# Plain fp32 dot products of the receiving rows in the graph-attention stage of a four-layer graph network

## The chip, the cores and the metric

The kernel runs on one core of a Trainium2 chip. The metric is device time in microseconds (us) of one execution; lower is better. TensorE (PE in the profile, PEld its weight loads), VectorE (DVE), ScalarE (ACT), GpSimd (POOL) and the DMA queues work side by side, each in the order of its own program, and meet at semaphores.

## The reference

Four graph layers run one after the other on 10000 nodes of 512 features and 5000 edges; after each layer the node features get a residual and a layer norm. The third layer, a graph attention (GAT), is the one that the change touches. For every edge it takes the transformed row of the sending node and, per head (8 heads of 64), one number from the sending row and one from the receiving row:

```python
h = (x @ W.T).reshape(n, h_, d_)
h_src = h[src]
e_src = jnp.einsum('ehd,hd->eh', h_src, a_src)
e_dst = jnp.einsum('ehd,hd->eh', h[dst], a_dst)
e = jax.nn.leaky_relu(e_src + e_dst, NEG_SLOPE)
```

A softmax over the edges of each receiving node and a weighted sum of `h_src` follow. Of the receiving row only `e_dst` is needed, eight numbers an edge. The first layer averages neighbours, the second and fourth are attentions with queries, keys and values.

## The kernel before

The edges are sorted by receiving node and held in 40 tiles of 128 slots. The program is a row of phases with a barrier after each; `edge_products` (L1233) is the phase that makes values and scores of every edge. It runs three times: for the two attention layers (tiles `qkv_...`) and for GAT (tiles `gat_...`). The argument `dots` tells them apart; in the code `attention` is true where there are none.

GAT's setup makes the matrix of dot weights `W.T a_dst` on the chip: sixteen plain fp32 matmuls of eight columns (L1420) give `ps_d`, 128 rows by 32 columns (four chunks of eight). ScalarE copies it into `dhi` in the reduced type fp32r (L1389), VectorE writes what that dropped into `dlo` (L1352), and TensorE waits for that (L1423) before its first tile.

Then each tile of 128 edges goes through five engines:

- GpSimd gathers the 128 sending rows `xo` and the 128 receiving rows `xk` from memory by index (L1333, L1334), four buffers of each; a buffer is gathered into again once TensorE has turned both.
- TensorE turns both, four chunks each, with the identity (L1432) into `ps_t`, two buffers.
- ScalarE copies each turned tile into an fp32r tile `hi` (L1398); VectorE subtracts that from the turned tile and writes the rest to `lo` (L1359).
- TensorE makes the values (L1454, with the helper's matmul at L624): for each of four chunks three fp32r matmuls of 512 columns, hi by hi, hi by lo, lo by hi. Then, in the same split manner, the dot products of the receiving rows (L1460): twelve fp32r matmuls with the turned rows as weights and eight columns of dot weights streaming.
- ScalarE copies the values out (L1410). VectorE multiplies them by `a_src` and sums by head (L1376, L1378), then adds the dot products (L1381), which gives the scores.

TensorE's order is written out by hand: at each step it turns tile m and then makes the products of tile m - 1. Ahead of the transposes it waits for the gather to have landed and for the splits of the tile that held the buffer before (L1431); ahead of the values for both splits of the tile (L1438) and for the last values to have been copied out (L1451); ahead of the dot products for the last scores to have been summed (L1457). The loops run four tiles to a turn. On GpSimd every fourth tile also adds one edge type's part of a gain table (L1338).

Of the kernel before, what the change touches and what calls it, by code (L numbers as in the profile page):

```python
# [7 lines left out]
F32 = mybir.dt.float32  # L8
F32R = mybir.dt.float32r
BF16 = mybir.dt.bfloat16  # L10
I32 = mybir.dt.int32
ACT = mybir.ActivationFunctionType
ALU = mybir.AluOpType
X = mybir.AxisListType.X

P = 128
N, D, E = 10000, 512, 5000
H, DH, DFF, NTYPE = 8, 64, 64, 8
KC = D // P
# [1213 lines left out]
def edge_products(nc, s, order, name, table, w_other, w_key, values, scores, dots=None, gain=None, shifted=None):  # L1233
# [3 lines left out]
    attention = dots is None  # L1237
    with phase(nc, name) as f:
# [3 lines left out]
        G = 2 if attention else 4  # L1242
        xo, xk = f.sb("xo", [P, G, D]), f.sb("xk", [P, G, D])
        prod = f.sb("prod", [P, 2, D])
        part = {(w, h): f.sb(f"x_{w}_{h}", [P, 2, D], F32R) for w in "ok" for h in ("hi", "lo")}
        ps_t = {(w, b): f.psum(f"t{w}{b}", [P, D]) for w in "ok" for b in range(2)}
        g_other = [f.sem(f"g_other{b}") for b in range(G)]
        g_key = [f.sem(f"g_key{b}") for b in range(G)]
        turned, hi_done, lo_done, v_done, v_read = (f.sem(n) for n in ("turned", "hi_done", "lo_done", "v_done", "v_read"))
# [5 lines left out]
        if attention:  # L1255
            q = f.sb("q", [P, 2, D])
            ps_q, ps_k, ps_v = f.psum("q", [P, D]), f.psum("k", [P, D]), f.psum("v", [P, D])
            q_done, k_done, q_read, k_read = (f.sem(n) for n in ("q_done", "k_done", "q_read", "k_read"))
        else:
            ps_v, ps_s = f.psum("v", [P, D]), f.psum("s", [P, D])  # L1260
            w_nat = f.sb("w_nat", [P, KC * D])
            acol, arow = f.sb("acol", [P, KC]), f.sb("arow", [P, D])
            blocks = f.sb("blocks", [P, KC, H])
            part_s = f.sb("part_s", [P, 2, H])
            multiplied, reduced = f.sem("multiplied"), f.sem("reduced")
            emb, pick, term = f.sb("emb", [P, NTYPE * H]), f.sb("pick", [P, ET]), f.sb("term", [P, ET * H])
            emb_loaded, gained = f.sem("emb_loaded"), f.sem("gained")
            dhi, dlo = f.sb("dhi", [P, KC * H], F32R), f.sb("dlo", [P, KC * H], F32R)
            ps_d = f.psum("d", [P, D])
            d_loaded, blocks_ready, d_done, d_hi, d_lo = (f.sem(n) for n in ("d_loaded", "blocks_ready", "d_done", "d_hi", "d_lo"))  # L1270

        @f.block.sync
        def _(sp):
# [70 lines left out]
        @f.block.vector  # L1344
        def _(dve):
            W.split_lo(nc, dve, first)
            if not attention:
                dve.wait_ge(d_loaded, 48)
                nc.vector.tensor_tensor(blocks[:], s.heads, acol[:].unsqueeze(2).to_broadcast([P, KC, H]),
                                        ALU.mult).then_inc(blocks_ready, 1)  # L1350
                dve.wait_ge(d_hi, 1)
                nc.vector.tensor_tensor(dlo[:], ps_d[:, 0:KC * H], dhi[:].bitcast(F32), ALU.subtract).then_inc(d_lo, 1)  # L1352

            def step(t):
                if t.exists(ET):
                    b = t.slot(2)
                    for j, w in enumerate("ok"):
                        dve.wait_ge(hi_done, 2 * t.m + 1 + j)
                        nc.vector.tensor_tensor(part[w, "lo"][:, b, :], ps_t[w, b][:], part[w, "hi"][:, b, :].bitcast(F32),  # L1359
                                                ALU.subtract).then_inc(lo_done, 1)  # L1360
                    if t.known() and t.m == 0:
                        W.split_lo(nc, dve, rest)
                t = t.back(1)
                if t.exists(ET):
                    b = t.slot(2)
                    out = scores[:, bass.ts(t.m, H)]
                    if attention:
                        dve.wait_ge(q_read, t.m + 1)
                        dve.wait_ge(k_done, t.m + 1)
                        nc.vector.tensor_tensor(prod[:, b, :], ps_k[:], q[:, b, :], ALU.mult).then_inc(k_read, 1)  # L1370
                        dve.wait_ge(k_read, t.m + 1)
                        nc.vector.tensor_reduce(out, prod[:, b, :].rearrange("p (h d) -> p h d", d=DH), X, ALU.add).then_inc(s_read, 1)
                    else:
                        v3 = prod[:, b, :].rearrange("p (h d) -> p h d", d=DH)
                        dve.wait_ge(v_read, t.m + 1)
                        nc.vector.tensor_tensor(prod[:, b, :], values[:, bass.ts(t.m, D)], arow[:], ALU.mult).then_inc(multiplied, 1)  # L1376
                        dve.wait_ge(multiplied, t.m + 1)
                        nc.vector.tensor_reduce(part_s[:, b, :], v3, X, ALU.add).then_inc(reduced, 1)  # L1378
                        dve.wait_ge(reduced, t.m + 1)
                        dve.wait_ge(s_done, t.m + 1)  # L1380
                        nc.vector.tensor_tensor(out, ps_s[:, 0:H], part_s[:, b, :], ALU.add).then_inc(s_read, 1)  # L1381
            tiles(dve, ET, 1, step)

        @f.block.scalar
        def _(act):
            W.split_hi(nc, act, first)
            if not attention:
                act.wait_ge(d_done, 1)
                nc.scalar.activation(dhi[:], ps_d[:, 0:KC * H], ACT.Copy).then_inc(d_hi, 1)  # L1389

            def step(t):
                if t.exists(ET):
                    b = t.slot(2)
                    for j, w in enumerate("ok"):
                        act.wait_ge(turned, 2 * t.m + 1 + j)
                        if t.reuses(2):
                            act.wait_ge(v_done if attention else s_done, t.m - 1)
                        nc.scalar.activation(part[w, "hi"][:, b, :], ps_t[w, b][:], ACT.Copy).then_inc(hi_done, 1)  # L1398
                    if t.known() and t.m == 0:
                        W.split_hi(nc, act, rest)  # L1400
                t = t.back(1)
                if t.exists(ET):
                    b = t.slot(2)
                    if attention:
                        act.wait_ge(q_done, t.m + 1)
                        if t.reuses(2):
                            act.wait_ge(k_read, t.m - 1)
                        nc.scalar.activation(q[:, b, :], ps_q[:], ACT.Copy, scale=DH ** -0.5).then_inc(q_read, 1)
                    act.wait_ge(v_done, t.m + 1)
                    nc.scalar.activation(values[:, bass.ts(t.m, D)], ps_v[:], ACT.Copy).then_inc(v_read, 1)  # L1410
            tiles(act, ET, 1, step)

        @f.block.tensor
        def _(pe):
            if not attention:
                pe.wait_ge(d_loaded, 48)
                pe.wait_ge(blocks_ready, 1)
                for m in range(KC):
                    for k in range(KC):
                        mm = pe.matmul(ps_d[:, m * H:(m + 1) * H], w_nat[:, k * D + m * P:k * D + (m + 1) * P], blocks[:, k, :],  # L1420
                                       start=k == 0, stop=k == KC - 1)
                mm.then_inc(d_done, 1)
                pe.wait_ge(d_lo, 1)  # L1423

            def step(t):
                if t.exists(ET):
                    b = t.slot(2)
                    for w, x, landed in (("o", xo, g_other), ("k", xk, g_key)):
                        pe.wait_ge(landed[t.slot(G)], 16 * t.turn(G) + 16)
                        if t.reuses(2):  # L1430
                            pe.wait_ge(lo_done, 2 * (t.m - 1))  # L1431
                        transpose_tile(pe, ps_t[w, b], x[:, t.slot(G), :], s.ident).then_inc(turned, 1)  # L1432
                t = t.back(1)
                if t.exists(ET):
                    b = t.slot(2)
                    hi = {w: part[w, "hi"][:, b, :] for w in "ok"}
                    lo = {w: part[w, "lo"][:, b, :] for w in "ok"}
                    pe.wait_ge(lo_done, 2 * t.m + 2)  # L1438
                    if attention:
                        if t.reuses(1):  # L1440
                            pe.wait_ge(q_read, t.m)
# [13 lines left out]
                    if not attention:  # L1455
                        if t.reuses(1):
                            pe.wait_ge(s_read, t.m)  # L1457
                        for k in range(KC):
                            for j, (xp, wp) in enumerate(((hi, dhi), (hi, dlo), (lo, dhi))):
                                mm = pe.matmul(ps_s[:, 0:H], xp["k"][:, bass.ts(k, P)], wp[:, bass.ts(k, H)],  # L1460
                                               start=k == 0 and j == 0, stop=k == KC - 1 and j == 2)
                        mm.then_inc(s_done, 1)
            tiles(pe, ET, 1, step)

# [764 lines left out]
```

## Time and profile before

| | us |
|---|---|
| median of 3 runs | 2639.51 (2637.66 to 2641.87) |
| the profiled execution | 2640.16 |
| its span | 2638.4 |
| TensorE matmuls busy | 2210.1 (84%) |
| TensorE weight loads busy | 1721.3 (65%) |
| VectorE busy | 1660.6 (63%) |
| GpSimd busy | 1208.6 (46%) |
| ScalarE busy | 1192.1 (45%) |

The span is the time from the first to the last instruction of one execution. Busy time counts an engine's instructions where they overlap only once; it is a sum over phases with different limits. A matmul instruction shows up with a weight load (LDWEIGHTS, the stationary operand, 128 by 128) and a MATMUL (the columns that stream); the duration of a MATMUL holds the way through the array, so the distance from start to start says what one costs in a row. The granted clock is TensorE's: 1.00 is 2.4 GHz and 0.50 is 1.2 GHz.

### The profile page before, as it was taken

What the parts mean: (1) busy time and instruction counts of PE and PEld (TensorE: products, weight loads), DVE (VectorE), ACT (ScalarE), POOL (GpSimd) and SP (SyncE); (2) the same over time, 40 slices, a digit from 0 to 9 for tenths busy, and PEclk for the clock granted to TensorE, in tenths of its full rate; (3) what the DMA queues carried; (4) which work ended last, traced back from release to release, by engine and by line L of the source; (5) the groups of instructions that cost most, each with busy time, mean ns of one, the idle gap of its engine ahead of it and who ended that gap; (6) DMA issues with size and microseconds to landing.
All of it is one profiled execution on the core that took longest, in us unless ns stands there. A gap on an engine that the chain in (4) does not pass through costs nothing. (4 is left out here: it accounts for less than half of the span.)

```text
span 2638.4 us, 41771 instructions
## 1 busy us (share of the span) xinstructions
PE 2210.1 (84%) x10740; PEld 1721.3 (65%) x10740; DVE 1660.6 (63%) x4519; ACT 1192.1 (45%) x2587; POOL 1208.6 (46%) x1030
## 2 busy tenths in 40 slices
PE   4469959996999996996999949977576589999775
PEld 3347748885888884774777748966222268888664
DVE  8768859996322224553899845569699932322397
ACT  3123338996222222333899833324377732222255
POOL 3545326775445451003788645410699622222076
PEclk8679979998999997997999969988899989999955
DMA  2154347775555553115799643323799932112153
GB/s 91 7 172 124 108 148 239 243 246 208 166 168 173 176 176 114 64 60 170 195 265 263 200 140 108 107 82 136 244 363 357 323 129 61 56 56 61 61 175 144
DMA packets 212729, 420.76 MB, mean 159 GB/s; under 512 B 47100, under 2 KB 48860, under 8 KB 211872
## 3 DMA queue, kind: packets, MB, share of 16 engines
q1 hardware_dynamic: 156960, 275.05, 30.3%
q0 software_dynamic: 55680, 144.72, 19.0%
q8 instruction: 31, 0.51, 0.1%
q14 instruction: 58, 0.48, 0.1%
HBM read 284.28 MB, written 148.32 MB: 164 GB/s over the span
## 5 line engine op out<-in xcount | busy, mean ns | idle before, releaser
L642 POOL DMA_INDIRECT qkv_xo<-x_d,other_idx x80 | 76.1, 952 | 443.2 <-PE qkv_ps_tk L631 415.6
L1370 DVE TENSOR_TENSOR qkv_prod<-qkv_ps_k,qkv_q 128x512 f32<-128x512 f32 x80 | 55.3, 691 | 313.6 <-PE qkv_ps_k L624 313.6
L1864 POOL DMA_INDIRECT ffn_x<-edge_out_d,place x80 | 125.8, 1573 | 239.5 <-DMA ffn_x<-x_d 226.3
L1410 ACT ACTIVATE values<-qkv_ps_v 128x512 f32 (+1 forms) x80 | 47.8, 597 | 392.9 <-PE qkv_ps_v L624 392.9
L642 POOL DMA_INDIRECT res_g<-edge_out_d,place x80 | 110.5, 1382 | 145.6 <-DMA res_shift<-in_gat_b 129.4
L1057 PE MATMUL agg_ps_r<-agg_v,agg_sel 128*128 128x256 f32 x320 | 135.0, 565 | 49.5 <-DVE agg_a L1192 25.8
L1359 DVE TENSOR_TENSOR qkv_x_o_lo<-qkv_ps_to,qkv_x_o_hi 128x512 fp32r<-128x512 f32 x80 | 55.3, 691 | 178.5 <-ACT qkv_x_o_hi L1398 178.3
L1601 PE MATMUL res_ps_y<-res_x,packed 128*128 128x512 f32 x160 | 94.5, 674 | 80.4 <-DMA res_x<-x_d 49.4
L942 ACT ACTIVATE agg_hi<-agg_ps_t 128x512 fp32r<-128x512 f32 x80 | 47.9, 598 | 227.3 <-PE agg_ps_t L631 227.3
L1658 POOL TENSOR_TENSOR sage_y<-sage_x,sage_half 128x512 f32<-128x512 f32 x80 | 103.7, 1296 | 84.3 <-ACT sage_z L696 66.3
L732 ACT ACTIVATE res_z<-res_y,res_n_rs 128x512 f32<-128x512 f32 x160 | 123.0, 805 | 27.3 <-DMA x_d<-res_z 15.8
L456 POOL DMA_INDIRECT table_d<-pay,slot x80 | 105.4, 1317 | 62.7 <-issue 62.3
L624 PE MATMUL agg_ps_o<-agg_w_hi,agg_hi 128*128 128x512 f32 x320 | 132.8, 415 | 0.6 <-DVE agg_lo L901 0.6
L624 PE MATMUL qkv_ps_q<-qkv_q_hi,qkv_x_k_hi 128*128 128x512 f32 x320 | 133.0, 416 | 0.0
L624 PE MATMUL sage_ps_o<-sage_wr_hi,sage_hi 128*128 128x512 f32 x320 | 131.9, 412 | 0.0
L1858 POOL TENSOR_TENSOR ffn_gained<-ffn_z,ffn_g 128x512 f32<-128x512 f32 x80 | 101.5, 1269 | 55.1 <-ACT ffn_z L1786 55.1
L624 PE MATMUL sage_ps_o<-sage_wr_hi,sage_lo 128*128 128x512 f32 x320 | 126.2, 394 | 0.0
L624 PE MATMUL qkv_ps_q<-qkv_q_hi,qkv_x_k_lo 128*128 128x512 f32 x320 | 125.8, 393 | 0.0
L624 PE MATMUL sage_ps_o<-sage_wr_lo,sage_hi 128*128 128x512 f32 x320 | 125.7, 393 | 0.0
L624 PE MATMUL agg_ps_o<-agg_w_hi,agg_lo 128*128 128x512 f32 x320 | 125.7, 393 | 0.0
L624 PE MATMUL qkv_ps_q<-qkv_q_lo,qkv_x_k_hi 128*128 128x512 f32 x320 | 125.4, 392 | 0.0
L624 PE MATMUL agg_ps_o<-agg_w_lo,agg_hi 128*128 128x512 f32 x320 | 125.2, 391 | 0.0
(356 smaller groups left out, 7257.1 us busy)
## 6 DMA issues: line engine op xcount, KB each, us to landing
edge_out_d<-agg_o SPq DMA_DIRECT2D x80, 256.0 KB, 2.0
sage_x<-in_x SPq DMA_DIRECT2D x80, 256.0 KB, 3.1
x_d<-sage_z SPq DMA_DIRECT2D x80, 256.0 KB, 2.7
qkv_nodes<-x_d SPq DMA_DIRECT2D x80, 256.0 KB, 2.9
xb_d<-qkv_nodes SPq DMA_DIRECT2D x80, 256.0 KB, 2.6
ffn_x<-x_d SPq DMA_DIRECT2D x80, 256.0 KB, 4.5
ffn_xb<-xb_d SPq DMA_DIRECT2D x80, 256.0 KB, 3.9
x_d<-ffn_z SPq DMA_DIRECT2D x80, 256.0 KB, 4.2
```

The costliest lines, as they stand in the source:

```text
L456: self.nc.gpsimd.indirect_dma_start(out=order.table, out_offset=bass.IndirectOffsetOnAxis(ap=order.slot_i[:, t.m:t.m + 1], axis=0), in_=or ...
L624: mm = pe.matmul(out, a[:, bass.ts(k, P)], b[name][:, bass.ts(k, w)], start=k == 0 and j == 0, stop=k == KC - 1 and j == 2)
L642: nc.gpsimd.indirect_dma_start(out=out, out_offset=None, in_=table, in_offset=bass.IndirectOffsetOnAxis(ap=idx[:, t.m:t.m + 1], axis=0)).t ...
L732: return self.nc.scalar.activation(out, x, ACT.Identity, bias=self.rs[:, r, 2 + again:3 + again], scale=self.rs[:, r, again:again + 1])
L942: nc.scalar.activation(hi[:, b, :], ps_t[b][:], ACT.Copy).then_inc(hi_done, 1)
L1057: pe.matmul(self.sum_half(t, h), self.sel[:, r, :], self.v[:, r, self.half(h)], start=True, stop=True).then_inc(self.summed[h], 1)
L1359: nc.vector.tensor_tensor(part[w, "lo"][:, b, :], ps_t[w, b][:], part[w, "hi"][:, b, :].bitcast(F32), ALU.subtract).then_inc(lo_done, 1)
L1370: nc.vector.tensor_tensor(prod[:, b, :], ps_k[:], q[:, b, :], ALU.mult).then_inc(k_read, 1)
L1601: mm = pe.matmul(out, s.ident, t, start=j == 0, stop=j == len(tiles_in) - 1)
L1658: nc.gpsimd.tensor_tensor(y[:, t9.slot(4), :], x[:, t9.slot(16), :], half[:, t9.slot(2), :], ALU.add).then_inc(y_done, 1)
L1858: nc.gpsimd.tensor_tensor(gained[:, b, :], z2[:, b, :], g2[:], ALU.mult).then_inc(gain_done, 1)
L1864: nc.gpsimd.indirect_dma_start(out=x[:, r, :], out_offset=None, in_=s.edge_out, in_offset=bass.IndirectOffsetOnAxis(ap=order.place[:, t.m: ...
```

## The change

In the GAT phase alone the receiving rows' turned tile is no longer split. ScalarE copies it into a plain fp32 tile `key_t`, and `ps_d` into a plain fp32 tile `dots_w`; the tiles `x_k_hi`, `x_k_lo`, `dhi` and `dlo` and VectorE's two splits for them are gone, and the dot products are four plain fp32 matmuls, one a chunk. `LO`, the count of splits a tile, is one there and two in the attention phases. TensorE waits for VectorE's split of the sending rows alone ahead of the values, for ScalarE's copies (`hi_done`) ahead of the dot products, and for `hi_done` of the earlier tile too where a transpose reuses a buffer.

```diff
--- before.py
+++ after.py
@@ -1242,7 +1242,9 @@
         G = 2 if attention else 4
         xo, xk = f.sb("xo", [P, G, D]), f.sb("xk", [P, G, D])
         prod = f.sb("prod", [P, 2, D])
-        part = {(w, h): f.sb(f"x_{w}_{h}", [P, 2, D], F32R) for w in "ok" for h in ("hi", "lo")}
+        halves = [("o", "hi"), ("o", "lo")] + ([("k", "hi"), ("k", "lo")] if attention else [])
+        LO = len(halves) // 2
+        part = {(w, h): f.sb(f"x_{w}_{h}", [P, 2, D], F32R) for w, h in halves}
         ps_t = {(w, b): f.psum(f"t{w}{b}", [P, D]) for w in "ok" for b in range(2)}
         g_other = [f.sem(f"g_other{b}") for b in range(G)]
         g_key = [f.sem(f"g_key{b}") for b in range(G)]
@@ -1265,9 +1267,9 @@
             multiplied, reduced = f.sem("multiplied"), f.sem("reduced")
             emb, pick, term = f.sb("emb", [P, NTYPE * H]), f.sb("pick", [P, ET]), f.sb("term", [P, ET * H])
             emb_loaded, gained = f.sem("emb_loaded"), f.sem("gained")
-            dhi, dlo = f.sb("dhi", [P, KC * H], F32R), f.sb("dlo", [P, KC * H], F32R)
+            dots_w, key_t = f.sb("dots_w", [P, KC * H]), f.sb("key_t", [P, 2, D])
             ps_d = f.psum("d", [P, D])
-            d_loaded, blocks_ready, d_done, d_hi, d_lo = (f.sem(n) for n in ("d_loaded", "blocks_ready", "d_done", "d_hi", "d_lo"))
+            d_loaded, blocks_ready, d_done, d_copied = (f.sem(n) for n in ("d_loaded", "blocks_ready", "d_done", "d_copied"))
 
         @f.block.sync
         def _(sp):
@@ -1348,13 +1350,11 @@
                 dve.wait_ge(d_loaded, 48)
                 nc.vector.tensor_tensor(blocks[:], s.heads, acol[:].unsqueeze(2).to_broadcast([P, KC, H]),
                                         ALU.mult).then_inc(blocks_ready, 1)
-                dve.wait_ge(d_hi, 1)
-                nc.vector.tensor_tensor(dlo[:], ps_d[:, 0:KC * H], dhi[:].bitcast(F32), ALU.subtract).then_inc(d_lo, 1)
 
             def step(t):
                 if t.exists(ET):
                     b = t.slot(2)
-                    for j, w in enumerate("ok"):
+                    for j, w in enumerate("ok"[0:LO]):
                         dve.wait_ge(hi_done, 2 * t.m + 1 + j)
                         nc.vector.tensor_tensor(part[w, "lo"][:, b, :], ps_t[w, b][:], part[w, "hi"][:, b, :].bitcast(F32),
                                                 ALU.subtract).then_inc(lo_done, 1)
@@ -1386,7 +1386,7 @@
             W.split_hi(nc, act, first)
             if not attention:
                 act.wait_ge(d_done, 1)
-                nc.scalar.activation(dhi[:], ps_d[:, 0:KC * H], ACT.Copy).then_inc(d_hi, 1)
+                nc.scalar.activation(dots_w[:], ps_d[:, 0:KC * H], ACT.Copy).then_inc(d_copied, 1)
 
             def step(t):
                 if t.exists(ET):
@@ -1395,7 +1395,8 @@
                         act.wait_ge(turned, 2 * t.m + 1 + j)
                         if t.reuses(2):
                             act.wait_ge(v_done if attention else s_done, t.m - 1)
-                        nc.scalar.activation(part[w, "hi"][:, b, :], ps_t[w, b][:], ACT.Copy).then_inc(hi_done, 1)
+                        whole = part[w, "hi"] if attention or w == "o" else key_t
+                        nc.scalar.activation(whole[:, b, :], ps_t[w, b][:], ACT.Copy).then_inc(hi_done, 1)
                     if t.known() and t.m == 0:
                         W.split_hi(nc, act, rest)
                 t = t.back(1)
@@ -1420,7 +1421,7 @@
                         mm = pe.matmul(ps_d[:, m * H:(m + 1) * H], w_nat[:, k * D + m * P:k * D + (m + 1) * P], blocks[:, k, :],
                                        start=k == 0, stop=k == KC - 1)
                 mm.then_inc(d_done, 1)
-                pe.wait_ge(d_lo, 1)
+                pe.wait_ge(d_copied, 1)
 
             def step(t):
                 if t.exists(ET):
@@ -1428,14 +1429,16 @@
                     for w, x, landed in (("o", xo, g_other), ("k", xk, g_key)):
                         pe.wait_ge(landed[t.slot(G)], 16 * t.turn(G) + 16)
                         if t.reuses(2):
-                            pe.wait_ge(lo_done, 2 * (t.m - 1))
+                            pe.wait_ge(lo_done, LO * (t.m - 1))
+                            if not attention:
+                                pe.wait_ge(hi_done, 2 * (t.m - 1))
                         transpose_tile(pe, ps_t[w, b], x[:, t.slot(G), :], s.ident).then_inc(turned, 1)
                 t = t.back(1)
                 if t.exists(ET):
                     b = t.slot(2)
-                    hi = {w: part[w, "hi"][:, b, :] for w in "ok"}
-                    lo = {w: part[w, "lo"][:, b, :] for w in "ok"}
-                    pe.wait_ge(lo_done, 2 * t.m + 2)
+                    hi = {w: part[w, "hi"][:, b, :] for w in "ok"[0:LO]}
+                    lo = {w: part[w, "lo"][:, b, :] for w in "ok"[0:LO]}
+                    pe.wait_ge(lo_done, LO * t.m + LO)
                     if attention:
                         if t.reuses(1):
                             pe.wait_ge(q_read, t.m)
@@ -1455,10 +1458,10 @@
                     if not attention:
                         if t.reuses(1):
                             pe.wait_ge(s_read, t.m)
+                        pe.wait_ge(hi_done, 2 * t.m + 2)
                         for k in range(KC):
-                            for j, (xp, wp) in enumerate(((hi, dhi), (hi, dlo), (lo, dhi))):
-                                mm = pe.matmul(ps_s[:, 0:H], xp["k"][:, bass.ts(k, P)], wp[:, bass.ts(k, H)],
-                                               start=k == 0 and j == 0, stop=k == KC - 1 and j == 2)
+                            mm = pe.matmul(ps_s[:, 0:H], key_t[:, b, bass.ts(k, P)], dots_w[:, bass.ts(k, H)],
+                                           start=k == 0, stop=k == KC - 1)
                         mm.then_inc(s_done, 1)
             tiles(pe, ET, 1, step)
```

## Rows read from the trace of the kernel before

**Rows 1.** windows: stretch, busy us (records) by engine, PEclk granted clock, DMA share, GB/s.

```profile
...
1300.00:1304.00 4.00, 4.00 (x27) 3.15 (x28) 3.81 (x14) 3.75 (x8) 3.33 (x4) 1.00 0.92 258
1529.00:1557.00 28.00, 6.97 (x32) 6.90 (x32) 3.32 (x8) 4.31 (x8) 10.51 (x12) 0.50 0.53 189
1557.00:1563.00 6.00, 5.89 (x22) 5.30 (x23) 2.82 (x5) 2.39 (x4) 2.54 (x3) 0.51 0.17 48
1563.00:1753.00 190.00, 190.00 (x1232) 170.73 (x1231) 106.72 (x190) 64.58 (x115) 83.64 (x92) 1.00 0.33 98
...
```

**Rows 2.** waits of 1563 to 1753: who waited for whom, us in total, times, longest.

```profile
...
ACT values L1410 <- PE gat_ps_v L624: 85.7, 39, 3.2
...
POOL gat_xo L642 <- PE gat_ps_tk L631: 69.1, 27, 2.7
...
```

**Rows 3.** timeline: start us, us, engine, line, operation, count; one tile's period.

```profile
...
1653.36 0.17 PE L1460 MATMUL gat_ps_s<-gat_dhi,gat_x_k_hi 128*128 128x8 f32 x1
1653.36 0.19 PEld L1460 LDWEIGHTS gat_ps_s<-gat_dlo,gat_x_k_hi 128*128 128x128 f32 x1
1653.39 0.25 PE L1460 MATMUL gat_ps_s<-gat_dlo,gat_x_k_hi 128*128 128x8 f32 x1
...
1653.65 0.60 ACT L1410 ACTIVATE values<-gat_ps_v 128x512 f32 x1 [2.19 <-PE gat_ps_v L624]
...
1654.48 0.19 PEld L1460 LDWEIGHTS gat_ps_s<-gat_dhi,gat_x_k_lo 128*128 128x128 f32 x1
...
1654.61 0.42 PEld L631 LDWEIGHTS gat_ps_to<-packed,gat_xo 128*128 128x128 f32 x4
...
1655.44 0.19 PEld L624 LDWEIGHTS gat_ps_v<-gat_v_hi,gat_x_o_hi 128*128 128x128 f32 x1
...
1655.94 0.17 DVE L1381 TENSOR_TENSOR scores<-gat_ps_s,gat_part_s 128x8 f32 x1
...
1657.05 0.68 DVE L1359 TENSOR_TENSOR gat_x_k_lo<-gat_ps_tk,gat_x_k_hi 128x512 fp32r<-128x512 f32 x1
...
1659.55 0.14 PEld L631 LDWEIGHTS gat_ps_to<-packed,gat_xo 128*128 128x128 f32 x1
...
```

**Rows 4.** tile gat_ps_s: engine, operation, count, ns min/median/max, first and last start us.

```profile
...
L1460 PEld LDWEIGHTS gat_ps_s<-gat_dhi,gat_x_k_hi x160: 187/192/193, 1564.2 to 1757.2; 128*128 128x128 f32 x160
...
```

**Rows 5.** line L1420, the setup's plain fp32 product, same columns.

```profile
...
L1420 PEld LDWEIGHTS gat_ps_d<-gat_blocks,gat_w_nat x32: 287/333/333, 1549.6 to 1556.2; 128*128 128x128 f32 x32
...
```

**Rows 6.** line L1966, a plain fp32 product of the feed-forward stage, same columns.

```profile
...
L1966 PEld LDWEIGHTS ffn_ps_f<-ffn_diag,ffn_zt x640: 188/192/193, 1250.4 to 1514.6; 128*128 128x128 f32 x160
...
```

**Rows 7.** timeline of 1300 to 1304, weight loads.

```profile
...
1301.23 0.86 PEld L1966 LDWEIGHTS ffn_ps_f<-ffn_diag,ffn_zt 128*128 128x128 f32 x7 [0.24 <-issue]
...
```

**Rows 8.** line L1431, TensorE's sequencer, same columns as rows 4.

```profile
...
L1431 PEldq EVENT_SEMAPHORE  x120: 51/51/51, 658.0 to 2469.1; - x120
L1431 PEldq FUSED_REGOPS  x81: 37/42/57, 676.3 to 2468.2; - x81
...
```

**Rows 9.** timeline, head of the stage.

```profile
...
1556.63 0.20 ACT L1389 ACTIVATE gat_dhi<-gat_ps_d 128x32 fp32r<-128x32 f32 x1 [14.18 <-PE gat_ps_d L1420]
1556.86 0.19 DVE L1352 TENSOR_TENSOR gat_dlo<-gat_ps_d,gat_dhi 128x32 fp32r<-128x32 f32 x1 [7.38 <-ACT gat_dhi L1389]
1557.11 0.72 PEld L631 LDWEIGHTS gat_ps_to<-packed,gat_xo 128*128 128x128 f32 x4 [0.60 <-DVE gat_dlo L1352]
...
1559.51 0.87 PEld L631 LDWEIGHTS gat_ps_tk<-packed,gat_xk 128*128 128x128 f32 x4
...
1560.49 0.29 PEld L624 LDWEIGHTS gat_ps_v<-gat_v_hi,gat_x_o_hi 128*128 128x128 f32 x1
...
```

**Rows 10.** timeline, tail of the stage.

```profile
...
1752.45 0.60 ACT L1410 ACTIVATE values<-gat_ps_v 128x512 f32 x1 [2.19 <-PE gat_ps_v L624]
...
1753.39 0.19 PEld L624 LDWEIGHTS gat_ps_v<-gat_v_hi,gat_x_o_hi 128*128 128x128 f32 x1
...
1758.54 0.17 DVE L1381 TENSOR_TENSOR scores<-gat_ps_s,gat_part_s 128x8 f32<-128x8 f32 x1
```

## The prediction

> **What bounds the kernel now.** The stretches with busy time by engine come first, since the change touches one stage only [rows 1]. The reader is to see that the stage of the graph-attention products runs from 1529 to 1759 us, 230 of a span of 2638.4, and that in its body, 1563 to 1753 us, TensorE's matmuls are busy 190.00 of 190.00 us at a granted clock of 1.00 (2.4 GHz), while VectorE has 106.72, GpSimd 83.64 and ScalarE 64.58. The list of waits for the same stretch says the rest [rows 2]: ScalarE waits for TensorE's value product 39 times, 85.7 us, GpSimd for its transposes 27 times, 69.1 us, and no row has TensorE waiting for anyone. So a tile's period is what TensorE issues. The timeline of one tile gives it [rows 3]: transposes begin at 1654.61 and, for the next tile, at 1659.55: 4.94 us. Within it the eight transposes take 1655.44 - 1654.61 = 0.83, and the dot products of the receiving rows, from the second weight load at 1653.36 to the twelfth at 1654.48, advance by 1.12 / 10 = 0.112 us for each load and matmul. The rest, 4.94 - 0.83 - 1.34 = 2.8 us, is the value product. There are 160 such pairs of each of three kinds [rows 4], so 12 a tile.
>
> **The change part by part.** *The dot products.* Twelve fp32r pairs a tile go, four plain fp32 matmuls of eight columns come. How many pairs is that? The stage's own setup has sixteen plain fp32 matmuls of eight columns (four by four chunks in the code) and 32 weight loads are recorded for them [rows 5]; the feed-forward stage has 4 x 80 = 320 plain matmuls on its line and 640 loads [rows 6]. So a plain matmul is two pairs, and four are eight. Their price: at clock 1.00 in the stretch 1300 to 1304 [rows 1], seven plain loads in a row take 0.86 us with the last's own 0.19, so (0.86 - 0.19) / 6 = 0.112 us each [rows 7], though 128 columns stream behind each of them and only eight will here. That equals the fp32r pace, and the loads' own medians are equal too, 192 ns [rows 4, 6]. A tile saves 12 - 8 = 4 pairs, 4 x 0.112 = 0.448 us, and the period becomes 4.49.
>
> The bounds of a pair: from above, the eight-column plain pairs of the setup, (1556.2 - 1549.6) / 31 = 0.213 us [rows 5], but those ran at a granted clock of 0.50 [rows 1]; then a tile takes 8 x 0.213 - 12 x 0.112 = 0.36 us more. From below, 0.03 us, the distance of the two matmuls at 1653.36 and 1653.39 whose loads were both in [rows 3]; then a tile saves 1.34 - 0.24 = 1.10 us. I take 0.112: it is the plain load at this stage's clock, and twelve loads in a row show that a queue of them does not run faster.
>
> The Trainium skill, FP8 and Floating Point Precision, section Matmul Precision (TensorE Precision Notes), has true fp32 as four passes through the array. Were each pass a weight load, this would be sixteen pairs instead of twelve, a loss; the two records a matmul [rows 5, 6] speak against that, and the case stands below with the slower rival.
>
> *VectorE.* One split of 0.68 us a tile goes, the one at 1657.05 [rows 3], 27 us over the stage. It lies in VectorE's idle time, 190 - 106.72 = 83 us, and gives nothing by itself.
>
> *ScalarE.* The same two evictions a tile; one now writes plain fp32 instead of fp32r. Its eviction of the values is already plain, 0.60 us [rows 3]; I cost the edit at nothing, and 64.58 busy of 190 covers a change of either sign.
>
> *Added waits.* The transposes wait for one more semaphore each, and the dot products for one more, all on evictions a period or more old, so none should hold. What they cost is dispatch: such a wait of TensorE's sequencer takes 51 ns [rows 8], and there is one a tile already on this line, 120 over the three stages of 40 tiles, with no idle TensorE in the stage. So nothing is charged. If they lay bare, three waits and a register operation of 42 ns by each [rows 8] are 3 x 0.093 = 0.28 us a tile; queued behind them would be the value product, whose eviction feeds VectorE. From below: nothing, as no wait is removed there whose release was late.
>
> *What is late next.* With the dot products 0.45 us shorter, the next value product asks for its weights at 1655.44 - 0.45 = 1654.99; it needs the last values read out, 1653.65 + 0.60 = 1654.25 [rows 3]. That leaves 0.7 us. The dot products need the last scores summed (1655.94 + 0.17 = 1656.11) and their second load, now at 1653.36 + 4.94 = 1658.30, comes to 1657.85. The split of the other rows, now the only one, is done by 1657.05, where today the second begins; its product asks for it at 1655.44 + 4.94 - 0.90 = 1659.48. GpSimd's gathers wait for TensorE [rows 2], four buffers deep. Nothing takes the place of the shortened work.
>
> *Head.* VectorE's split of the dot weights leaves TensorE's way: it can start 0.06 us (the same handover as now) after ScalarE's copy ends at 1556.63 + 0.20, at 1556.89 instead of 1557.11 [rows 9]. The first value product also no longer waits for the split of the receiving rows: its weights can follow the transposes, 1559.51 + 4 x 0.213 = 1560.36 instead of 1560.49. Together 0.35; as TensorE is at clock 0.51 until 1563 [rows 1] and the rise need not move with it, half could be lost. I take 0.25.
>
> *Tail.* The stage ends with the last scores, at 1758.54 [rows 10], and these hang on the last values: from their read-out over product and reduction to the scores it is 1655.94 - 1653.65 = 2.29 us mid-stage [rows 3], and the tile's dot products, under 1.5 us, lie beside that. So the last tile saves 0. The last value product follows the dot products directly at 1753.39. It needs the values read out by 1752.45 + 0.60, and a handover, say 1753.11 to 1753.15; of its 0.45 some 0.25 are left.
>
> **Sum.** 38 x 0.448 = 17.0, head 0.25, tail 0.25: 17.5 us. The profiled execution took 2640.16 us, 1.76 of it around the span, which gives 2622.7; it lay 0.65 above the median of the runs. From the median 2639.51 the forecast is 2622.0.
>
> **Rivals.** (a) *The dispatch of the added waits lies bare.* For it: the sequencer handles in order, and the value product stands behind the waits. Against: TensorE has no idle time with the present ones, and the dot products give it eight instructions less to issue a tile. Price 0.28 x 39 = 11, gain 6.5: 2633; partly bare, 2627 to 2633.
> (b) *Something else holds the period at 4.94.* The candidates are the read-out of the values (0.7 us of slack) and GpSimd in the tiles where it also adds the edge types. Against it, 106.72 and 83.64 of 190 busy. The time would be 2639.
> (c) *Slower: a plain weight load costs more than a reduced one when only eight columns hide it.* It decides at 12 x 0.112 / 8 = 0.168 us a pair. For it: the one run of plain eight-column pairs paced 0.213. Against: half the clock there, and 0.112 for the plain loads at full clock. The price is +0.36 x 38 = 14: 2653. Were a plain matmul four loads and not two, a tile would have 16: +4 x 0.112 x 38 = 17, 2657.
> By the Trainium skill, TensorE: Matmul & The Clock Gate, section Weight-path perf modes, the fast weight load is on for 128 weights of any type but FP32, which would make the plain load the dearer one; equal medians of 192 ns [rows 4, 6] do not bear that out.
> (d) *It does not do what it says.* Were a plain matmul of eight columns one pair and not two, eight pairs would go: 8 x 0.112 x 38 = 34, 2605; 32 loads for sixteen matmuls [rows 5] speak against it. The two attention stages share the function; there the count of splits stays two and no wait is added, so they should not move.
>
> **How the numbers follow.** Forecast 0.84, its own range 2616 to 2627 (the runs before span 4.2 us, and head, tail and the pace add 2); (a) 0.06; (b) 0.04; (c) 0.04; much faster, by (d) or by cheaper pairs, 0.02. A measurement here can tell about 0.2%, 5.3 us: faster means under 2634.2. Faster 0.84 + 0.06 + 0.02 = 0.92, same 0.04, slower 0.04. The range 2615 to 2630 takes in half of (a); the ends of a pair's bounds, 2639.5 - 1.10 x 38 = 2598 and 2653, stay outside, with (b), (c) and (d) 0.10 together.
>
> **What would show it.** In the changed profile the dot products have 320 loads, not 480, about 0.112 us apart at clock 1.00; transposes of neighbouring tiles start 4.49 us apart; TensorE stays without idle time in the body; VectorE has 40 instructions of 0.68 us less; the stages before 1529 us are unmoved and those after are 17 us earlier. Loads 0.17 us apart or more, 640 of them, a clock under 1.00 in the body, or a row of TensorE waiting for the values would make the prediction wrong.

## The result, and the profile after

The changed kernel takes 2622.85 us, the median of five runs (2620.34 to 2625.91), where the kernel before takes 2639.51, also the median of five. The ratio is 0.9937 with a 95% interval of 0.9926 to 0.9948: 16.7 us less, between 14 and 19.5.

The profiled execution took 2620.34 us. The first two lines of the page, with busy time, share and instructions:

```profile
span 2618.5 us, 41440 instructions
...
PE 2184.1 (83%) x10580; PEld 1697.7 (65%) x10580; DVE 1637.1 (63%) x4478; ACT 1192.1 (46%) x2587; POOL 1209.4 (46%) x1030
...
```

These are 160 matmuls and 160 weight loads fewer than the 10740 of each before, as 40 tiles with four pairs (a weight load and its matmul) less must give. The stretches of the stage, which answer [rows 1]:

```profile
...
1529.00:1557.00 28.00, 6.03 (x29) 6.07 (x29) 3.50 (x10) 4.40 (x7) 10.80 (x12) 0.50 0.55 189
1557.00:1563.00 6.00, 5.71 (x25) 5.33 (x25) 1.39 (x2) 2.59 (x5) 1.73 (x2) 0.50 0.05 10
1563.00:1735.00 172.00, 172.00 (x1074) 152.71 (x1073) 83.91 (x152) 64.06 (x114) 84.54 (x93) 1.00 0.37 110
...
```

TensorE is still busy through the whole body, 172.00 of 172.00 us at clock 1.00; VectorE fell from 106.72 of 190 to 83.91 of 172. The waits of the body against [rows 2]:

```profile
...
ACT values L1411 <- PE gat_ps_v L624: 83.0, 38, 2.7
...
POOL gat_xo L642 <- PE gat_ps_tk L631: 55.1, 27, 2.3
...
```

The others still wait for TensorE, and still no row has TensorE waiting. One tile of the timeline, against [rows 3]:

```profile
...
1637.32 0.51 PEld L631 LDWEIGHTS gat_ps_to<-packed,gat_xo 128*128 128x128 f32 x4
...
1640.87 1.08 PEld L1463 LDWEIGHTS gat_ps_s<-gat_dots_w,gat_key_t 128*128 128x128 f32 x8
1641.10 0.95 PE L1463 MATMUL gat_ps_s<-gat_dots_w,gat_key_t 128*128 128x8 f32 x8
1641.38 0.60 ACT L1411 ACTIVATE values<-gat_ps_v 128x512 f32 x1 [2.19 <-PE gat_ps_v L624]
1641.79 0.51 PEld L631 LDWEIGHTS gat_ps_to<-packed,gat_xo 128*128 128x128 f32 x4
...
1642.70 0.19 PEld L624 LDWEIGHTS gat_ps_v<-gat_v_hi,gat_x_o_hi 128*128 128x128 f32 x1
...
```

From 1637.32 to 1641.79 is the new period, 4.47 us for 4.94. Eight pairs stand between the value product and the transposes. The value product's weights go in at 1642.70; the values were read out at 1641.38 + 0.60 = 1641.98, which leaves 0.72 us of slack. The dot products' loads, against [rows 4]:

```profile
...
L1463 PEld LDWEIGHTS gat_ps_s<-gat_dots_w,gat_key_t x320: 187/192/192, 1564.8 to 1739.6; 128*128 128x128 f32 x160
...
```

320 where 480 were. The line of the added wait on TensorE's sequencer, against [rows 8]:

```profile
...
L1434 PEldq EVENT_SEMAPHORE  x40: 51/51/51, 1562.6 to 1729.2; - x40
...
```

Head and tail of the stage, against [rows 9, 10]:

```profile
...
1550.62 0.19 DVE L1351 TENSOR_TENSOR gat_blocks<-packed,gat_acol 128x32 f32<-128x32 f32 x1 [6.19 <-DMA gat_acol<-in_a_dst_col]
...
1557.97 0.20 ACT L1389 ACTIVATE gat_dots_w<-gat_ps_d 128x32 f32<-128x32 f32 x1 [14.26 <-PE gat_ps_d L1421]
1558.22 0.71 PEld L631 LDWEIGHTS gat_ps_to<-packed,gat_xo 128*128 128x128 f32 x4 [0.38 <-ACT gat_dots_w L1389]
...
1561.48 0.33 PEld L624 LDWEIGHTS gat_ps_v<-gat_v_hi,gat_x_o_hi 128*128 128x128 f32 x1
...
```

```profile
...
1735.04 0.86 PEld L1463 LDWEIGHTS gat_ps_s<-gat_dots_w,gat_key_t 128*128 128x128 f32 x7
1735.33 0.60 ACT L1411 ACTIVATE values<-gat_ps_v 128x512 f32 x1 [2.19 <-PE gat_ps_v L624]
1736.04 0.19 PEld L624 LDWEIGHTS gat_ps_v<-gat_v_hi,gat_x_o_hi 128*128 128x128 f32 x1
...
1741.18 0.17 DVE L1381 TENSOR_TENSOR scores<-gat_ps_s,gat_part_s 128x8 f32<-128x8 f32 x1
```

### The profile page after: what moved, and what is told of

Read it like the earlier page. It is cut to its first block and busy times, and to the rows that moved or that the text cites. A ratio compares the mean times of both kernels' runs of the same rounds, so it can differ in the third digit from the quotient of the medians.

```text
span 2618.5 us, 41440 instructions
## 1 busy us (share of the span) xinstructions
PE 2184.1 (83%) x10580; PEld 1697.7 (65%) x10580; DVE 1637.1 (63%) x4478; ACT 1192.1 (46%) x2587; POOL 1209.4 (46%) x1030
```

## The experiments

Theory: the stage's time is the number of pairs of weight load and matmul that TensorE has to issue for the dot products, 0.112 us each, and nothing else of the change counts. Rivals: the freed VectorE; the type of the operands; the columns; and a wait that soon takes over. Each experiment starts from the changed kernel. Periods are read between the first transposes of two neighbouring tiles.

**Twelve pairs again.**

```diff
-                        for k in range(KC):
+                        for j in range(6):
+                            k = j % KC
                             mm = pe.matmul(ps_s[:, 0:H], key_t[:, b, bass.ts(k, P)], dots_w[:, bass.ts(k, H)],
-                                           start=k == 0, stop=k == KC - 1)
+                                           start=j == 0, stop=j == 5)
```

> Six plain matmuls a tile instead of four: the first two chunks of the dot products are done twice, so the scores change; the split stays away and all waits stay. Theory (the time is the count of load-and-matmul pairs on TensorE, 0.112 us each): 12 pairs, the tile's period goes from 4.47 to 4.92 us, 38 x 0.45 = 17 us, 2640, back at the kernel before. Rival (the gain came from VectorE, freed of a split, or from the waits): the time stays near 2623, and the period under 4.6.

2637.61 us, ratio to the kernel before 0.9991 (0.9982 to 1.0001). The loads and the period:

```profile
...
L1464 PEld LDWEIGHTS gat_ps_s<-gat_dots_w,gat_key_t x480: 187/192/192, 1564.7 to 1757.2; 128*128 128x128 f32 x160
...
```

```profile
...
1639.90 0.51 PEld L631 LDWEIGHTS gat_ps_to<-packed,gat_xo 128*128 128x128 f32 x4
...
1644.82 0.51 PEld L631 LDWEIGHTS gat_ps_to<-packed,gat_xo 128*128 128x128 f32 x4
...
```

4.92 us. With the pairs back the gain is gone, though VectorE is as free as in the changed kernel and all waits are the changed kernel's. That leaves 0.02 us a tile under the 4.94 of before; *four reduced pairs* shows where they come from.

**The split back on VectorE.**

```diff
-        LO = len(halves) // 2
+        LO = 2
...
+            key_lo = f.sb("key_lo", [P, 2, D], F32R)
...
-                    for j, w in enumerate("ok"[0:LO]):
+                    for j, w in enumerate("ok"):
                         dve.wait_ge(hi_done, 2 * t.m + 1 + j)
-                        nc.vector.tensor_tensor(part[w, "lo"][:, b, :], ps_t[w, b][:], part[w, "hi"][:, b, :].bitcast(F32),
+                        whole, rest_of = (part[w, "hi"][:, b, :].bitcast(F32), part[w, "lo"]) if attention or w == "o" else (key_t[:, b, :], key_lo)
+                        nc.vector.tensor_tensor(rest_of[:, b, :], ps_t[w, b][:], whole,
                                                 ALU.subtract).then_inc(lo_done, 1)
...
```

> VectorE's split of the receiving rows is back, 0.68 us a tile, into a tile that nobody reads, and TensorE waits for it as before; the dot products stay four plain matmuls. Theory: the split lies in VectorE's idle time, period 4.47 us, 2623. Rival (the freed VectorE is the gain): 4.94 us and 2640.

2620.83 us, 0.9927 (0.9910 to 0.9944). The split's instructions, the body's stretch and the period:

```profile
...
L1361 DVE TENSOR_TENSOR gat_key_lo<-gat_ps_tk,gat_key_t x40: 678/680/692, 1560.8 to 1733.9; 128x512 fp32r<-128x512 f32 x40
...
```

```profile
...
1563.00:1735.00 172.00, 172.00 (x1074) 152.65 (x1073) 106.79 (x191) 64.06 (x114) 84.64 (x93) 1.00 0.38 110
...
```

```profile
...
1641.84 0.51 PEld L631 LDWEIGHTS gat_ps_to<-packed,gat_xo 128*128 128x128 f32 x4
...
1646.31 0.51 PEld L631 LDWEIGHTS gat_ps_to<-packed,gat_xo 128*128 128x128 f32 x4
...
```

VectorE is back at 106.79 us of work in the same 172, and the period is still 4.47. The removed split gave nothing.

**128 columns instead of eight.**

```diff
-                            mm = pe.matmul(ps_s[:, 0:H], key_t[:, b, bass.ts(k, P)], dots_w[:, bass.ts(k, H)],
+                            mm = pe.matmul(ps_s[:, 0:P], key_t[:, b, bass.ts(k, P)], s.ident,
```

> The four plain matmuls stream the identity's 128 columns instead of eight columns of dot weights, so the scores are other numbers. Theory (a pair costs its weight load, 0.112 us, and up to 128 columns hide in it): period 4.47 to 4.50 us, 2623. Rival (columns count at this clock, or eight columns were cheaper than the feed-forward row said): the period rises by 8 x 0.02 us or more, over 4.6, 2629 and up.

2623.56 us (two runs), 0.9937 (0.9915 to 0.9959).

```profile
...
L1463 PE MATMUL gat_ps_s<-packed,gat_key_t x320: 270/275/275, 1566.9 to 1742.5; 128*128 128x128 f32 x160
...
```

```profile
...
1639.63 0.47 PEld L631 LDWEIGHTS gat_ps_to<-packed,gat_xo 128*128 128x128 f32 x4
...
1644.13 0.47 PEld L631 LDWEIGHTS gat_ps_to<-packed,gat_xo 128*128 128x128 f32 x4
...
```

4.50 us: sixteen times the columns cost 0.03 us a tile over all eight pairs. So the columns do not set a pair's price. The weight load does: two matmuls whose loads were both in lie 0.03 us apart [rows 3]. And the feed-forward row with its 128 columns was the right one to take it from.

**Four pairs.**

```diff
-                        for k in range(KC):
+                        for k in range(2):
...
-                                           start=k == 0, stop=k == KC - 1)
+                                           start=k == 0, stop=k == 1)
```

> Two plain matmuls a tile, the first two chunks only, so the scores lack half of the receiving rows' product. Theory: four pairs less, period 4.03 us, 38 x 0.447 = 17 us less than the changed kernel, 2606; the values are read out some 0.2 us before the next value product asks. Rival (another wait sets the period soon below 4.47, the read-out of the values or GpSimd): a period over 4.2, 2612 and up.

2604.44 us, 0.9865 (0.9848 to 0.9881).

```profile
...
1640.23 0.51 PE L1463 MATMUL gat_ps_s<-gat_dots_w,gat_key_t 128*128 128x8 f32 x4
1640.49 0.51 PEld L631 LDWEIGHTS gat_ps_to<-packed,gat_xo 128*128 128x128 f32 x4
...
1640.96 0.47 PEld L631 LDWEIGHTS gat_ps_tk<-packed,gat_xk 128*128 128x128 f32 x4
...
1641.40 0.19 PEld L624 LDWEIGHTS gat_ps_v<-gat_v_hi,gat_x_o_hi 128*128 128x128 f32 x1
...
1644.51 0.51 PEld L631 LDWEIGHTS gat_ps_to<-packed,gat_xo 128*128 128x128 f32 x4
...
```

From 1640.49 to 1644.51 it is 4.02 us; over 32 periods the mean is 4.03. Again 0.112 for each pair left out, and the next value product follows its transposes at once: its load comes 1641.40 - 1640.96 = 0.44 us after the first load of the receiving rows' transposes.

**Two pairs.**

```diff
-                        for k in range(KC):
+                        for k in range(1):
...
-                                           start=k == 0, stop=k == KC - 1)
+                                           start=k == 0, stop=k == 0)
```

> One plain matmul a tile, the first chunk only, so the scores lack three quarters of the receiving rows' product. By the count of pairs alone the period would be 4.47 - 6 x 0.112 = 3.80 us and the time 2597. Theory: here the values' read-out ends it. From the changed kernel's trace a value product asks for weights at 1638.23, its values are read out at 1641.38 + 0.60 = 1641.98, and with a handover of 0.1 to 0.2 the next one begins at 1642.1 or later: period 3.9 to 3.95, 2601 to 2603, and TensorE shows its first waits for ScalarE. Rival (only the pairs count): 3.80, 2597, no wait.

2599.57 us, 0.9847 (0.9830 to 0.9863).

```profile
...
1641.74 0.50 PEld L631 LDWEIGHTS gat_ps_to<-packed,gat_xo 128*128 128x128 f32 x4
...
1642.01 0.60 ACT L1411 ACTIVATE values<-gat_ps_v 128x512 f32 x1 [2.27 <-PE gat_ps_v L624]
1642.22 0.47 PEld L631 LDWEIGHTS gat_ps_tk<-packed,gat_xk 128*128 128x128 f32 x4
...
1642.72 0.19 PEld L624 LDWEIGHTS gat_ps_v<-gat_v_hi,gat_x_o_hi 128*128 128x128 f32 x1
...
1645.62 0.22 PEld L631 LDWEIGHTS gat_ps_to<-packed,gat_xo 128*128 128x128 f32 x1
```

The period is 3.88 here and 3.87 in the mean of 32, not the 3.80 that six pairs less would give. The reader is to see why in the second and fourth lines: the values are read out at 1642.01 + 0.60 = 1642.61, and the load of the next value product comes 0.11 later, 0.50 us after the first load of the receiving rows' transposes at 1642.22 where it was 0.44 with four pairs. So the read-out is now last. The first three periods of this run are still 3.80 to 3.82 us: there the read-out begins 0.17 us after the transposes' first load, and later 1642.01 - 1641.74 = 0.27. The expectation had the mechanism right and its floor 0.03 to 0.08 too high: with the handover of 0.11 that is measured here its own numbers give 1641.98 + 0.11 - 1638.23 = 3.86. It also expected TensorE to show waits; the body's list has none (the one that the stage shows, 0.7 us, is the last value product's, with no transposes ahead of it). A delay of 0.06 lies under the recorded duration of the matmul before, and only the distance of the loads shows it.

**More waits.**

```diff
                             if not attention:
-                                pe.wait_ge(hi_done, 2 * (t.m - 1))
+                                for _ in range(5):
+                                    pe.wait_ge(hi_done, 2 * (t.m - 1))
```

> The wait that the change adds at each transposed tile stands there five times, eight waits more a tile, all long met. Theory (the sequencer's dispatch lies under TensorE's work): period 4.47, 2623. Rival (their dispatch lies bare, 0.05 to 0.09 us each): the period rises by 0.4 to 0.7 us, 2638 to 2650.

2620.06 us (two runs), 0.9921 (0.9901 to 0.9941).

```profile
...
L1435 PEldq EVENT_SEMAPHORE  x192: 51/51/51, 1564.6 to 1731.6; - x192
...
```

```profile
...
1639.23 0.51 PEld L631 LDWEIGHTS gat_ps_to<-packed,gat_xo 128*128 128x128 f32 x4
...
1643.71 0.51 PEld L631 LDWEIGHTS gat_ps_to<-packed,gat_xo 128*128 128x128 f32 x4
...
```

There are 192 recorded waits on the line, where the changed kernel has 40 (the profile does not list every wait: the program has 380 and 76), and the period is 4.48 here and 4.47 in the mean of 32. The 152 more, of 51 ns each, would be 0.2 us a tile if they lay bare. So the dispatch of waits that are long met lies under TensorE's work.

**Four reduced pairs.**

```diff
-            dots_w, key_t = f.sb("dots_w", [P, KC * H]), f.sb("key_t", [P, 2, D])
+            dots_w, key_t = f.sb("dots_w", [P, KC * H], F32R), f.sb("key_t", [P, 2, D], F32R)
```

> The receiving rows and their dot weights in fp32r without the part that this drops: four fp32r matmuls a tile, four pairs, so the scores are rounded. Theory: a pair costs the same in either type, period 4.03 to 4.05 as with two plain matmuls, 2606. In the kernel before, the first transpose's weight load starts with its matmul, 0.11 us behind the last fp32r pair; after plain pairs it starts with that pair, and 0.02 us a tile come from there. So this should lie 0.02 over the two plain matmuls' period. Rival (a reduced load is cheaper or dearer than a plain one): a period that differs by 4 x 0.02 or more.

2607.12 us (two runs), 0.9872 (0.9852 to 0.9892).

```profile
...
1640.21 0.50 PE L1463 MATMUL gat_ps_s<-gat_dots_w,gat_key_t 128*128 128x8 f32 x4
...
1640.57 0.42 PEld L631 LDWEIGHTS gat_ps_to<-packed,gat_xo 128*128 128x128 f32 x4
...
1641.40 0.19 PEld L624 LDWEIGHTS gat_ps_v<-gat_v_hi,gat_x_o_hi 128*128 128x128 f32 x1
...
1644.62 0.42 PEld L631 LDWEIGHTS gat_ps_to<-packed,gat_xo 128*128 128x128 f32 x4
...
```

From 1640.57 to 1644.62 it is 4.05 us. It has as many pairs as the two plain matmuls above and is 0.02 slower, at the place that was expected. After the plain pairs of *four pairs* the transposes' first load starts at 1640.49, 0.26 after the first pair's matmul at 1640.23; here it is 1640.57 - 1640.21 = 0.36. Of these 0.10 the transposes give 0.08 back: from their first load to the value product's it takes 1641.40 - 1640.57 = 0.83 here and 1641.40 - 1640.49 = 0.91 there. So a plain and a reduced load cost the same in a row, and the passage from reduced pairs to a transpose costs 0.02 more than that from plain ones. This version lies 1.3% under the kernel before and about 16 us under the changed one; it pays with the receiving rows' products of rounded factors.

## Why the prediction was right

The forecast was 2622.0 in a range of 2615 to 2630, the median is 2622.85; 17.5 us were forecast and 16.7 measured. The mechanism held: fewer pairs on an engine that has no idle time. Two terms were missed in size: the head, and 0.02 us of the period. That the medians lie within 1 us of the forecast is in part luck, as the interval alone is 14 to 19.5.

- **Two pairs a plain matmul, eight a tile.** 320 loads instead of 480. *Twelve pairs again* and *four pairs* show that the count is what the stage pays for, and the 320 rule out one pair a plain matmul, rival (d).
- **0.112 us a pair.** In the tail's lines seven plain loads take 0.86 us with the last's own 0.19, (0.86 - 0.19) / 6 = 0.112, with eight columns, at clock 1.00. Of the bounds, 0.213 belonged to the half clock and 0.03 to two loads that were already in. The slower rival, a plain load over 0.168, falls with this, and so does that of sixteen loads a tile. By the Trainium skill, TensorE: Matmul & The Clock Gate, section Weight-path perf modes, only loads of other types than FP32 are to get the fast weight load. If fp32r counts as such a type, the plain load should be the dearer one; *four reduced pairs* and *four pairs*, both at clock 1.00, show no plain load dearer than a reduced one.
- **The period.** 4.49 was forecast and 4.47 came: 0.467 us a tile instead of 0.448. The missing term of 0.02 is the passage to the transposes; in the whole 38 x 0.02 = 0.8 us.
- **VectorE's split at nothing, the waits at nothing.** Both shown, by *the split back on VectorE* and *more waits*. Rival (a) falls.
- **Next late.** The read-out of the values was named with 0.7 us of slack; the profile has 0.72. In *two pairs* six pairs less take 6 x 0.112 = 0.67 of it, and the 0.05 left are 0.06 short of the handover of 0.11, which is the delay seen there. For rival (b), a period of 4.94, the read-out would have had to come 0.72 + 0.47 - 0.11 = 1.08 us later than it does.
- **Tail.** 0.25 of a tile's saving was to be left, as the last value product has to wait for the read-out. Its load comes 1736.04 - 1735.04 = 1.00 us after the dot products' second load, and 0.11 after the read-out at 1735.93. In the profile before, whose second load is the line below, the same distance is 1753.39 - 1752.16 = 1.23: 0.23 saved.

```profile
...
1752.16 0.19 PEld L1460 LDWEIGHTS gat_ps_s<-gat_dlo,gat_x_k_hi 128*128 128x128 f32 x1
...
```

- **Head.** The two parts that were named are there: from the copy's end (1557.97 + 0.20 = 1558.17) to the first load it takes 0.05 where it took 0.28, and the first value product follows 1561.48 - 1558.22 = 3.26 us later instead of 3.38. Together that is 0.35, of which 0.25 was forecast for fear that half could be lost to the clock. The clock gave instead of taking. From the first value product's load to the third tile's transposes it takes 1565.75 - 1561.48 = 4.27 us where it took 1565.69 - 1560.49 = 5.20; four pairs less explain 0.47 of these 0.93. The rest goes with the granted clock: the stage runs about 1 us later, but the clock rises at nearly the same time, in the half microsecond before 1563.0 in the kernel before and soon after 1563.0 in the changed one, so more of this work ran at 1.00. In *twelve pairs again*, with the same head, it rose before 1562.5 though the first transpose came later still, at 1558.74; so the rise does not follow the head, and this part of the gain is put down to the run and not to the change.

Of the kernel before:

```profile
...
1562.50:1563.00 0.50, 0.50 (x3) 0.40 (x2) 0.00 (x0) 0.00 (x0) 0.50 (x1) 0.65 0.48 123
...
1565.69 0.42 PEld L631 LDWEIGHTS gat_ps_to<-packed,gat_xo 128*128 128x128 f32 x4
...
```

Of the changed kernel:

```profile
...
1563.00:1563.50 0.50, 0.50 (x4) 0.42 (x3) 0.00 (x0) 0.00 (x0) 0.27 (x1) 0.95 0.69 221
...
1565.75 0.51 PEld L631 LDWEIGHTS gat_ps_to<-packed,gat_xo 128*128 128x128 f32 x4
...
```

- **The stages before 1529 us** were to be unmoved. The last load of the feed-forward product starts at 1515.0 instead of 1514.6, and the setup, where VectorE waits for the load of the dot weights, begins at 1550.62 instead of 1549.29. So the first transpose comes 1.11 us later, 1558.22 for 1557.11, in spite of the shorter head. This start moves with the run: kernels with the same setup begin it at 1549.58 (*two pairs*) and 1553.42 (*four pairs*), of which 2.6 us are there already at the feed-forward product's last load. A head of 0.25 us could not have been told in that.

Over the stage this adds up. From the setup's start to the last scores it takes 1741.18 - 1550.62 = 190.56 us where it took 1758.54 - 1549.29 = 209.25: 18.7 less, of which 38 x 0.467 = 17.7 are the periods, 0.23 the tail and 0.7 the head, half of it the clock's. The later start takes 1.3 of it back, so that the last scores begin 17.4 us earlier. The profiled executions differ by 19.8. Of the other 2.4 us 2.3 lie between these scores and the second attention stage, whose program is the same: 363.4 us in the profile before and 361.2 in the new one, where the experiments have 360.7 to 362.5. The attention stages did not move; their period is 9.07 us in both profiles. Runs of one kernel are 4 to 8 us apart.

## What to carry to other kernels

Count weight loads, not matmuls or multiplications, where few columns stream: a split product in three reduced matmuls was twelve loads a tile here, the plain one eight, and VectorE's split fell away besides. Take the price of a load from a row at the same clock, even if it streams more columns. In this stage, where one engine has no idle time, work taken from another engine was worth nothing. What the next wait will be can be read off as the slack between its release and its use, with the handover taken off.

## What the runs showed of the hardware

- A weight load of 128 by 128 and its matmul paced 0.112 us at clock 1.00 in plain fp32 and in fp32r, with eight columns; 128 columns behind the plain loads added 0.03 us over eight pairs.
- Every plain fp32 matmul was recorded as two weight loads and two matmuls: 320 of each for 160 in the program.
- The change from fp32r pairs to a transpose costs 0.02 us more than from plain fp32 pairs: 4.05 against 4.03 us a tile with four pairs each, and 4.94 against 4.92 with twelve.
- A delay of TensorE of 0.06 us a tile, some 2.4 us over the stage, was not listed as a wait (*two pairs*); it is seen only in the distance of loads.
